# Where an expert's second half, its output and its gated product stand in each pair of attention heads

## The chip, the cores and the metric

The program runs on the 8 cores of one Trainium2 chip. Each core takes 4 of the 32 sequences, and no core talks to another. The metric is the device time of one execution in microseconds, which the slowest core sets. Engines: PE multiplies matrices, DVE (VectorE) and ACT (ScalarE) work on what PE leaves in its result banks (PSUM), POOL (GpSimd) takes small side jobs, and SP issues the DMAs.

## The reference

One transformer layer: attention with relative positions, and then a mixture of 8 experts, of which two count for each row.

```python
x = x + attention(layernorm(x), ...)      # 32 x 256 x 128, 16 heads of width 8
    q, k, v = split(x @ W_qkv + b_qkv); q = q / sqrt(8)
    score = q.k + q.rel_emb_k[clip(j - i, -64, 64) + 64]
    ctx = softmax(score) @ (v, and rel_emb_v[same index]); return ctx @ W_out + b_out
x = x + ffn(layernorm(x), ...)            # 8 experts, inner width 256
    weights = softmax of the two largest of x @ gate, 0 for the other six
    mult = silu(x @ w0[n]) * (x @ w1[n])  # every expert n
    return sum over n of weights[n] * (mult @ wo[n])
```

## The kernel before, in words

A core's attention is cut into 64 slots: 4 sequences, 2 halves of 128 query rows, 8 slots of 2 heads each. Every engine has its own program, written in a loop over pairs of slots; "pair 42" is slots 42 and 43. An engine works its own list strictly in the order written, and semaphores hold it where it needs another engine. So the place of a line in these five loops is all that sets the order.

What one pair does:

- **PE** makes the scores of its two slots (`scores_and_logits`, L554; L547 makes the relative logits of slots 6 and 7 ahead), into banks SA and SB, RB and PT. It transposes the exponentials of the *pair before* with two calls of `transposes` (L605), both into the single bank PT. I call them the first and the second transposes.
- **DVE** adds the bias and takes the row minimum (`head_logits`, L1010), once for each slot, with a copy of the logits between them (`take_logits`, L998).
- **ACT** runs `take_pT` (copies PT out, L869), `exps` (L854, two of them), `take_pT` and `exps` again. The second scores' logits need the bank PT back, so the next pair's scores wait for the second `take_pT`.

After every 8 slots PE adds the relative values: `value_products` (L622, bank GX) at the end of pairs 32, 40, 48, 56, 64, and `context` (L639, L642, GX) at the end of the pair after. Between the two DVE makes `own_rows` (`mown`, L1021) from GX. A few steps once in a sequence go through bank LX, by the tables PRE and POST: `XS` (L769: the transposed input of the experts, copied out by ACT at L910 and L914 and split by POOL at L447), `GATE` (L776), `CN_T` (L754), `OUT_PROJ` (L761), `VALUES` (L538), the stacks of queries and keys (L513, L501), and on DVE `residual`, `normalise_2` (L1056) and the gate's weights (`gate_weights`, L1085 and L1088).

From pair 28 on, each pair also carries one expert j of the 32 (4 sequences x 8):

- PE: `hidden(j, 0)` (six matmuls L665 to L667, bank H0) right behind the scores, `hidden(j, 1)` (bank H1) later in the pair, and `output(j - 1)` (L680, eight matmuls in the trace, bank GX; LX in the pairs that start with slot 2 of eight).
- ACT: `tanh(j)` (L876) on H0. DVE: `silu(j)` (L1092) which frees H0, `gated(j)` (L1098) which multiplies by H1 and frees it, `add_expert(j - 1)` (L1110, two instructions), which adds the output to the rows.

`hidden(j, 0)` waits for `silu(j - 1)`, `hidden(j, 1)` and `output(j - 1)` wait for `gated(j - 1)`. After pair 64 attention is over, and the last 13 experts follow one another (the tail), with an output two pairs behind its hidden halves.

Of the kernel before, what the change touches and what calls it, by code (L numbers as in the profile page):

```python
# [29 lines left out]
SL = 8  # L30
NU = NB * NC
NS = SL * NU
# [12 lines left out]

PRE = {"SUMS": (-16, 0), "NORM": (-14, 0), "ROWS_T": (-12, 0), "PROJECT": (-11, 0), "HI_LO": (-10, 0),
       "STACK0": (-8, 0), "STACK1": (-8, 0), "STACK2": (-6, 0), "STACK3": (-4, 0), "VALUES": (-9, 0)}
POST = {"CX0": (14, 0), "CX1": (22, 0), "CN_T": (23, 1), "OUT_PROJ": (24, 1), "NORM2": (25, 1), "XS": (26, 1),
        "GATE": (27, 1), "GATE_SUM": (28, 0), "WEIGHTS": (28, 1)}
EV_AT = 9  # L50
CTX_AT = (11,11)
# [11 lines left out]
HALVES = {}  # L63
# [5 lines left out]
def expert_bank(j, i):  # L69

    return i + 2 * ((j - J_TAIL) % 2) if j >= J_TAIL else i
# [10 lines left out]
WO_AT = {}  # L82
# [5 lines left out]
def output_bank(j):  # L88
# [2 lines left out]
    if j >= J_TAIL:  # L91
        return 2 * (j % 2)
    return 1 if WO_SLOT_OF[j] % SL == (EV_AT + 1) % SL else 0


def output_last(s):


    return s < NS and s % SL not in ((EV_AT - 1) % SL, (CTX_AT[0] - 1) % SL)


def heads_of(n):
# [21 lines left out]
def layer_program(nc, x, w_qkv, small, sel_in, ek_win, pick_in, w0, w1, wo, out):  # L124
    ctx = ExitStack()
    with ctx:
# [333 lines left out]
        def _(pe):  # L460
# [187 lines left out]
            def hidden(j, i):  # L648
                b, e = divmod(j, NE)
                o = HB[expert_bank(j, i)]  # L650
                before = last_in_bank(j, i)
                if j % NE == 0 and i == 0:
                    pe.wait_ge(s_xw_hi, b + 1)
                    pe.wait_ge(s_xw_lo, b + 1)
                    if j == 0:
                        pe.wait_ge(s_part, 16)
                if before is not None:
                    pe.wait_ge((s_ag, s_ug)[before[1]], before[0] + 1)
                elif o is SA or o is SB_:
                    pe.wait_ge(s_ttr, 2 * NS)  # L660
                elif o is H1:
                    pe.wait_ge(s_la, (FFN_SLOT - FFN_SLOT % 2 + LEAD) // 2)
                for m in range(NM):
                    cols, o_m = slice(P * m, P * m + P), o[:, S * m:S * m + S]
                    mm(o_m, w01_hi[:, i, e, cols], xw_hi[:, b % 2, :], start=True, stop=False)  # L665
                    mm(o_m, w01_hi[:, i, e, cols], xw_lo[:, b % 2, :], start=False, stop=False)  # L666
                    last = mm(o_m, w01_lo[:, i, e, cols], xw_hi[:, b % 2, :], start=False, stop=True)  # L667
                last.then_inc((s_h0, s_h1)[i], 1)

            def output(j):  # L670
                b, e = divmod(j, NE)
                k = output_bank(j)
                taken = (gx_taken, lx_taken, rb_taken)[k]
                free(taken)
                pe.wait_ge(s_ug, j + 1)
                if j == 0:
                    pe.wait_ge(s_wo_in, 64)
                for c in range(NC):
                    for m in range(NM):
                        last = mm(OUTB[k][:, D * c:D * c + D], act_of[j % RING][:, S * m + P * c:S * m + P * c + P],  # L680
                                  wo_sb[:, e, m, :], start=(m == 0), stop=(m == NM - 1))
                last.then_inc(s_wo, 1)
                taken.append((s_add, 2 * j + 2))
# [97 lines left out]
            for slot in range(0, SLOTS, 2):  # L781
                fill = FILL.get(slot, (0, 0, 0))
                keep_busy(fill[0], H0)
                scores_and_logits(slot)
                if 2 * slot in STACK:
                    stacks(STACK[2 * slot])
                for h in HALVES.get(slot, []):
                    hidden(*divmod(h, 2))
                if slot == CONST_SLOT:
                    far_rows()  # L790
                chain(2 * slot)
                keep_busy(fill[1], H0)
                if 2 <= slot < NS + 2:
                    transposes(slot - 2)
                if slot == CONST_SLOT:
                    far_out()
                chain(2 * slot + 1)
                if not output_last(slot):
                    for j in WO_AT.get(slot, []):
                        output(j)  # L800
                for h in HALVES.get(slot + 1, []):
                    hidden(*divmod(h, 2))
                chain(2 * slot + 2)
                keep_busy(fill[2], H0)
                if 2 <= slot < NS + 2:
                    transposes(slot - 1)
                chain(2 * slot + 3)
                if output_last(slot):
                    for j in WO_AT.get(slot, []):
                        output(j)  # L810
                if slot + 1 in EV:
                    value_products(EV[slot + 1])
                for part in CTX.get(slot + 1, []):
                    context(*part)
# [133 lines left out]
        def _(dve):  # L948
# [146 lines left out]
            def gated(j):  # L1095
                dve.wait_ge(s_ag, j + 1)
                dve.wait_ge(s_h1, j + 1)
                V.tensor_tensor(act_of[j % RING], act_of[j % RING], HB[expert_bank(j, 1)][:, :],  # L1098
                                ALU.mult).then_inc(s_ug, 1)
# [68 lines left out]
            for slot in range(0, SLOTS, 2):  # L1168
                if slot < NS:
                    head_logits(slot)  # L1170
                if output_last(slot - 2):
                    for j in WO_AT.get(slot - 2, []):
                        add_expert(j)
                if slot - 1 in EV:
                    own_rows(EV[slot - 1], 0)
                    own_rows(EV[slot - 1], 1)
                if slot + LEAD < NS:
                    take_logits(slot + LEAD)
                for b, g in STACK.get(2 * slot, []):
                    if g % 2 == 1:  # L1180
                        take_stack(b, g, (GX, LX)[g // 2])
                if slot < NS:
                    head_logits(slot + 1)
                chain(2 * slot)
                if slot == CONST_SLOT:
                    dve.wait_ge(s_far_ps, 2)
                    V.tensor_tensor(bout_far[:, :, :], LX[:, 0:NC * D].rearrange("p (c d) -> p c d", c=NC),
                                    bout_sb.unsqueeze(1).to_broadcast([P, NC, D]), ALU.add).then_inc(s_bout, 1)
                chain(2 * slot + 1)
                if not output_last(slot):  # L1190
                    for j in WO_AT.get(slot, []):
                        add_expert(j)
                for h in HALVES.get(slot, []):
                    silu(h // 2)
                chain(2 * slot + 2)
                for h in HALVES.get(slot + 1, []):
                    gated(h // 2)
                chain(2 * slot + 3)


# [64 lines left out]
```

## Time and profile before

| what | value |
|---|---|
| median of 3 runs (lowest, highest) | 263.95 us (263.31, 266.94) |
| the profiled execution's own time | 261.75 us |
| its span on the slowest core, core 4 | 259.2 us |
| spans of the eight cores | 254.3 to 259.2 us |
| busy share of core 4's span | PE 82%, weight loads 69%, DVE 69%, ACT 53%, POOL 17% |
| mean granted PE clock, eight cores | 0.941 to 0.970 |

The time holds the span and 2.55 us around it (261.75 - 259.2). Busy shares are means over stages: the stage with experts and attention runs from about 96 to 216 us of core 4's span, the tail behind it to 257.

### The profile page before, as it was taken

The numbers are of one execution on the slowest core, as the hardware profiler recorded it, in microseconds if no ns is written. First come the engines' busy times: TensorE is split into PE (matmuls) and PEld (weight loads), VectorE is DVE, ScalarE is ACT, GpSimd is POOL, SyncE is SP. The second block draws the span as 40 slices with busy tenths as digits, with TensorE's granted clock in tenths as the row PEclk, the third lists the DMA queues.
The fourth block names the chain that finished last, engine by engine and source line by source line (L and its number), as shares of the span: only waits on it lengthen the run. The fifth ranks groups of instructions, "written<-read, shape, count | busy, mean of one in ns | idle before, by whom it ended". The sixth has DMA issues, their size and how long they took to land.

```text
span 259.2 us, 7629 instructions; the slowest of 8 cores (254.3 to 259.2 us)
## 1 busy us (share of the span) xinstructions
PE 212.9 (82%) x2941; PEld 179.8 (69%) x2949; DVE 179.6 (69%) x599; ACT 138.4 (53%) x299; POOL 43.5 (17%) x60
## 2 busy tenths in 40 slices
PE   6661787896796898989878799889978998979994
PEld 1340554673674687788767797778868888979994
DVE  1561976636755579877967759686986677578984
ACT  1230679678557676766755547557744562232220
POOL 7141524222734110011101100000011000011000
PEclk9795599999999999999999799999997999999999
DMA  6957779879889737536663527746570000000000
GB/s 148 291 139 194 186 193 210 229 183 237 253 230 254 176 98 186 155 94 154 148 132 63 110 71 149 160 95 134 162 178 9 0 23 4 3 0 4 20 0 20
DMA packets 43699, 33.01 MB, mean 127 GB/s; under 512 B 1936, under 2 KB 43280, under 8 KB 43536
## 3 DMA queue, kind: packets, MB, share of 16 engines
q1 hardware_dynamic: 43232, 32.01, 49.9%
q10 hardware_dynamic: 432, 0.53, 0.9%
q8 instruction: 23, 0.38, 0.6%
q14 instruction: 12, 0.10, 0.1%
HBM read 18.38 MB, written 14.17 MB: 126 GB/s over the span
## 4 chain that ended last, share of the span: by engine, by line
PE 59%; DMA 12%; DVE 9%; ACT 9%; issue 9%; SPq 0%; DVEq 0%; ACTq 0%
PE pt_b L605 7%; DMA bias<-lscr 7%; PE gx_b L639 6%; PE h_b L665 5%; PE gx_b L680 4%; PE gx_b L622 4%; ACT prob L854 4%; PE h_b L667 4%; PE h_b L666 4%; DMA lscr<-lrow 3%; PE sa_b L554 3%; PE h_b L687 3%; PE rb_b L680 3%; PE gx_b L642 2%; ACT pT L869 2%
## 5 line engine op out<-in xcount | busy, mean ns | idle before, releaser
L854 ACT ACTIVATE prob<-sneg,nmax 128x256 f32<-128x256 f32 x128 | 57.7, 502 | 8.8 <-DVE nmax L1010 8.8
L869 ACT ACTIVATE pT<-pt_b 128x512 f32<-128x512 f32 x64 | 38.2, 596 | 38.7 <-PE pt_b L605 38.4
L1010 DVE CUSTOM_DVE_ANT_0 sneg<-sa_b,bias 128x256 f32<-128x256 f32 x64 | 24.5, 421 | 39.8 <-PE sa_b L554 28.8
L605 PE MATMUL pt_b<-small_sb,prob 128*128 128x128 f32 x256 | 41.4, 286 | 2.6 <-ACT pT L869 1.1
L605 PEld LDWEIGHTS pt_b<-small_sb,prob 128*128 128x128 f32 x256 | 30.1, 145 | 9.9 <-issue 7.7
L665 PE MATMUL h_b<-xw_hi,w_hi 128*128 128x256 f32 x104 | 33.9, 326 | 0.5 <-DVE ffn L1092 0.4
L667 PE MATMUL h_b<-xw_hi,w_lo 128*128 128x256 f32 x104 | 29.6, 285 | 0.0
L666 PE MATMUL h_b<-xw_lo,w_hi 128*128 128x256 f32 x104 | 29.5, 284 | 0.0
L554 PE MATMUL sa_b<-qk 32*128 32x256 f32 x64 | 16.6, 336 | 11.2 <-DVE nmax L1010 8.1
L1010 DVE CUSTOM_DVE_ANT_0 sneg<-sb_b,bias 128x256 f32<-128x256 f32 x64 | 24.3, 416 | 0.0
L639 PE MATMUL gx_b<-pT,val 128*32 128x128 f32 x512 | 21.7, 283 | 2.1 <-DVE mown L1021 2.1
L665 PEld LDWEIGHTS h_b<-xw_hi,w_hi 128*128 128x128 f32 x104 | 19.8, 190 | 3.3 <-DVE ffn L1092 1.2
L680 PE MATMUL gx_b<-wo_sb,ffn 128*128 128x128 f32 x160 | 21.5, 277 | 0.4 <-DVE resid L1110 0.4
L876 ACT ACTIVATE ffn<-h_b 128x512 f32<-128x512 f32 x26 | 15.3, 588 | 11.9 <-PE h_b L667 11.9
L1092 DVE SCALAR_TENSOR_TENSOR ffn<-ffn,h_b 128x512 f32<-128x512 f32 x26 | 17.7, 680 | 5.7 <-ACT ffn L876 5.5
L554 PEld LDWEIGHTS sa_b<-qk 32*128 32x128 f32 x64 | 9.8, 190 | 16.7 <-DVE nmax L1010 7.9
L680 PEld LDWEIGHTS gx_b<-wo_sb,ffn 128*128 128x128 f32 x160 | 19.4, 191 | 1.0 <-DVE resid L1110 0.9
L666 PEld LDWEIGHTS h_b<-xw_lo,w_hi 128*128 128x128 f32 x104 | 20.0, 192 | 0.0
L1021 DVE TENSOR_TENSOR mown<-gx_b,own 128x1024 f32<-128x1024 f32 x16 | 18.8, 1217 | 1.6 <-PE gx_b L622 1.6
L667 PEld LDWEIGHTS h_b<-xw_hi,w_lo 128*128 128x128 f32 x104 | 19.9, 191 | 0.0
L1098 DVE TENSOR_TENSOR ffn<-ffn,h_b 128x512 f32<-128x512 f32 x26 | 17.8, 686 | 0.8
L622 PE MATMUL gx_b<-pT,evt 128*32 128x64 f32 x768 | 12.4, 220 | 7.1 <-ACT pT L869 4.7
(160 smaller groups left out, 470.1 us busy)
## 6 DMA issues: line engine op xcount, KB each, us to landing
lscr<-lrow SPq DMA_DIRECT2D x32, 384.0 KB, 4.8
bias<-lscr SPq DMA_DIRECT2D x32, 384.0 KB, 5.8
lscr<-pT SPq DMA_DIRECT2D x4, 256.0 KB, 6.6
pT<-vscr SPq DMA_DIRECT2D x1, 1024.0 KB, 7.9
ffn<-w SPq DMA_DIRECT2D x4, 256.0 KB, 6.8
wo_sb<-w SPq DMA_DIRECT2D x4, 256.0 KB, 6.9
wo_sb<-wo SPq DMA_DIRECT2D x4, 256.0 KB, 5.7
resid<-x SPq DMA_DIRECT2D x4, 128.0 KB, 6.0
```

The lines of the kernel that those rows point to most:

```text
L554: return mm(SCORE[s % 2][:, S * i:S * i + S], qk[rows, b % 2, g, 0, P * c:P * c + P], qk[rows, b % 2, g, 1, :], start=True, stop=True)
L605: last = tr(PT[:, S * kc + P * i:S * kc + P * i + P], prob[:, s % 4, i, P * kc:P * kc + P], ident)
L622: last = mm(GX[32 * m:32 * m + 32, 64 * a:64 * a + 64], evt[:, c, at, :], pT[:, w % 2, kc, :, 4 * t:4 * t + 4], start=(k == 0), stop=(k == ...
L639: mm(GX[32 * m:32 * m + 32, P * g:P * g + P], val[:, b % 2, kc, 4 * g + m, :], pT[:, w % 2, kc, 4 * g + m, :], start=(kc == 0), stop=False)
L665: mm(o_m, w01_hi[:, i, e, cols], xw_hi[:, b % 2, :], start=True, stop=False)
L666: mm(o_m, w01_hi[:, i, e, cols], xw_lo[:, b % 2, :], start=False, stop=False)
L667: last = mm(o_m, w01_lo[:, i, e, cols], xw_hi[:, b % 2, :], start=False, stop=True)
L680: last = mm(OUTB[k][:, D * c:D * c + D], act_of[j % RING][:, S * m + P * c:S * m + P * c + P], wo_sb[:, e, m, :], start=(m == 0), stop=(m ...
L854: f(prob[:, s % 4, i, :], sneg[:, s % 2, i, :], ACT.Exp, bias=nmax[:, s % 2, i:i + 1], scale=-1.0).then_inc(s_exp, 1)
L869: f(pT[:, w % 2, :, h0:h0 + 5:4, :], PT[:, :].rearrange("p (c h q) -> p c h q", c=NC, h=2), ACT.Copy).then_inc(s_pt, 1)
L1010: V.tensor_tensor_reduce(out=sneg[:, s % 2, i, :], in0=SCORE[s % 2][:, S * i:S * i + S], in1=bias[:, q % 4, 2 * (s % 2) + i, col:col + S], ...
L1021: V.tensor_tensor(mown[:, 4 * half:4 * half + 4, :, :].rearrange("p a h (e q) -> p (a h) e q", e=4), GX[:, S * half:S * half + S].rearrang ...
```

## The change

1. PE: `hidden(j, 1)` moves from between the two transposes to behind the second, in every pair.
2. PE and DVE: `output(j - 1)` stands between the two transposes in every pair. Before, that was so in the pairs that start with slot 0 or 2 of eight; in those with slot 4 or 6 it came behind the second transposes, and its `add_expert` in the next pair. Now `add_expert` is in the same pair always, ahead of `silu(j)`.
3. DVE: `gated(j)` moves from the end of its pair into the next pair, behind the first `head_logits` and ahead of `own_rows` and `take_logits`.
4. `XS` moves half a pair ahead: on PE from behind the first transposes to ahead of them, on ACT its two copies from behind `exps` and `tanh` to ahead of `take_pT`.

```diff
-         ... "NORM2": (25, 1), "XS": (26, 1),
+         ... "NORM2": (25, 1), "XS": (26, 0),
...
-def output_last(s):
-    return s < NS and s % SL not in ((EV_AT - 1) % SL, (CTX_AT[0] - 1) % SL)
...  PE
-                if not output_last(slot):
-                    for j in WO_AT.get(slot, []):
-                        output(j)
-                for h in HALVES.get(slot + 1, []):
-                    hidden(*divmod(h, 2))
+                for j in WO_AT.get(slot, []):
+                    output(j)
                 chain(2 * slot + 2)
                 keep_busy(fill[2], H0)
                 if 2 <= slot < NS + 2:
                     transposes(slot - 1)
+                for h in HALVES.get(slot + 1, []):
+                    hidden(*divmod(h, 2))
                 chain(2 * slot + 3)
-                if output_last(slot):
-                    for j in WO_AT.get(slot, []):
-                        output(j)
...  DVE, behind head_logits(slot)
-                if output_last(slot - 2):
-                    for j in WO_AT.get(slot - 2, []):
-                        add_expert(j)
+                for h in HALVES.get(slot - 1, []):
+                    gated(h // 2)
...
-                if not output_last(slot):
-                    for j in WO_AT.get(slot, []):
-                        add_expert(j)
+                for j in WO_AT.get(slot, []):
+                    add_expert(j)
                 for h in HALVES.get(slot, []):
                     silu(h // 2)
                 chain(2 * slot + 2)
-                for h in HALVES.get(slot + 1, []):
-                    gated(h // 2)
                 chain(2 * slot + 3)
```

No instruction is added or taken away. PE in pair 42 before, from the first transposes (L605) to the context; L769 is `XS`, L680 `output`, the six rows from L665 `hidden(j, 1)`, L776 `GATE`:

```order
L605 MATMUL pt_b<-small_sb,prob 128x128 x4
L769 MATMUL lx_b<-small_sb,cn 128x128 x2
L680 MATMUL lx_b<-wo_sb,ffn 128x128 x4
L665 MATMUL h_b<-xw_hi,w_hi 128x256
L666 MATMUL h_b<-xw_lo,w_hi 128x256
L667 MATMUL h_b<-xw_hi,w_lo 128x256
...
L605 MATMUL pt_b<-small_sb,prob 128x128 x4
L776 MATMUL lx_b<-small_sb,xs 128x8 x2
L639 MATMUL gx_b<-pT,val 32x128 x8
```

PE in the same place now; the line numbers of the changed kernel are 6 lower here:

```order
L763 MATMUL lx_b<-small_sb,cn 128x128 x2
L599 MATMUL pt_b<-small_sb,prob 128x128 x4
L674 MATMUL lx_b<-wo_sb,ffn 128x128 x4
L599 MATMUL pt_b<-small_sb,prob 128x128 x4
L659 MATMUL h_b<-xw_hi,w_hi 128x256
L660 MATMUL h_b<-xw_lo,w_hi 128x256
L661 MATMUL h_b<-xw_hi,w_lo 128x256
...
L770 MATMUL lx_b<-small_sb,xs 128x8 x2
L633 MATMUL gx_b<-pT,val 32x128 x8
```

`XS` went ahead of the first transposes, and `hidden(j, 1)` behind the second. DVE from the gate's weights in pair 44 (L1088) into pair 46 before; L1092 is `silu`, L1098 `gated`, L1010 `head_logits`, L1110 `add_expert`:

```order
L1088 TENSOR_TENSOR wf<-wa,wb 128x16
L1092 SCALAR_TENSOR_TENSOR ffn<-ffn,h_b 128x512
L1098 TENSOR_TENSOR ffn<-ffn,h_b 128x512
L1010 ISA sneg,nmax<-sa_b,bias 128x256
L1010 ISA nmax 128x1
...
L1110 SCALAR_TENSOR_TENSOR resid<-gx_b,wf,resid 128x128 x2
L998 COPY lrow<-rb_b 128x384
```

DVE in the same place now (weights L1078, `add_expert` L1100, `silu` L1082, `head_logits` L1000, `gated` L1088, `take_logits` L988):

```order
L1078 TENSOR_TENSOR wf<-wa,wb 128x16
L1100 SCALAR_TENSOR_TENSOR resid<-gx_b,wf,resid 128x128 x2
L1082 SCALAR_TENSOR_TENSOR ffn<-ffn,h_b 128x512
L1000 ISA sneg,nmax<-sa_b,bias 128x256
L1000 ISA nmax 128x1
...
L1088 TENSOR_TENSOR ffn<-ffn,h_b 128x512
L988 COPY lrow<-rb_b 128x384
```

The two adds of the expert before went ahead of `silu`, and `gated` behind the first `head_logits` of the next pair.

## Rows read from the trace of the kernel before

**Rows 1.** The page, part 1: busy time, share of the span, instructions of each engine.

```profile
PE 212.9 (82%) x2941; PEld 179.8 (69%) x2949; DVE 179.6 (69%) x599; ACT 138.4 (53%) x299; POOL 43.5 (17%) x60
```

**Rows 2.** The view of cores: the two longest spans, mean granted clock.

```profile
core 3: 258.9 us, clock 0.941
core 4: 259.2 us, clock 0.952
```

**Rows 3.** Waits of PE, whole span of core 4: total us, times, longest.

```profile
PE gx_b L622 <- ACT pT L869: 4.7, 6, 0.8
PE lx_b L680 <- ACT xs L910: 4.0, 2, 2.0
...
PE lx_b L538 <- DVE cn L1037: 2.6, 2, 1.5
...
PE lx_b L513 <- issue: 1.4, 1, 1.4
...
PE lx_b L769 <- DVE cn L1056: 1.4, 1, 1.4
```

**Rows 4.** Timeline of core 4, pair 30: start, length, engine, line; idle time before.

```profile
102.70 0.60 PE L605 MATMUL pt_b<-small_sb,prob 128*128 128x128 f32 x4
...
103.33 0.60 ACT L869 ACTIVATE pT<-pt_b 128x512 f32<-128x512 f32 x1 [1.32 <-PE pt_b L605]
...
103.83 0.90 ACT L854 ACTIVATE prob<-sneg,nmax 128x256 f32<-128x256 f32 x2
...
104.63 0.58 ACT L876 ACTIVATE ffn<-h_b 128x512 f32<-128x512 f32 x1
...
105.11 0.59 ACT L869 ACTIVATE pT<-pt_b 128x512 f32<-128x512 f32 x1
...
105.84 0.35 PE L554 MATMUL sa_b<-qk 32*128 32x256 f32 x1 [0.25 <-ACT pT L869]
```

**Rows 5.** The same timeline in pairs 32 and 34.

```profile
107.10 0.62 PE L605 MATMUL pt_b<-small_sb,prob 128*128 128x128 f32 x4
...
111.01 1.55 PE L622 MATMUL gx_b<-pT,evt 128*32 128x64 f32 x96 [0.78 <-ACT pT L869]
...
112.48 0.38 PE L554 MATMUL sa_b<-qk 32*128 32x256 f32 x1
...
113.71 2.35 DVE L1021 TENSOR_TENSOR mown<-gx_b,own 128x1024 f32<-128x1024 f32 x2
...
116.36 0.64 PE L639 MATMUL gx_b<-pT,val 128*32 128x128 f32 x16
```

**Rows 6.** Windows view, 139 to 152 us, core 0, then core 4; clock third from last.

```profile
139.00:152.00 13.00, 10.98 (x222) 10.17 (x211) 8.92 (x31) 6.10 (x15) 0.73 (x1) 1.00 0.26 64
139.00:152.00 13.00, 10.98 (x209) 10.15 (x198) 7.40 (x25) 5.62 (x13) 0.73 (x1) 0.87 0.29 63
```

**Rows 7.** First scores: pair 42 on core 4, pair 44 on core 0 and on core 4.

```profile
139.70 0.38 PE L554 MATMUL sa_b<-qk 32*128 32x256 f32 x1
149.58 0.38 PE L554 MATMUL sa_b<-qk 32*128 32x256 f32 x1
151.17 0.38 PE L554 MATMUL sa_b<-qk 32*128 32x256 f32 x1
```

**Rows 8.** Groups by line, whole span: count, busy us, mean ns, idle before.

```profile
L1098 DVE TENSOR_TENSOR ffn<-ffn,h_b 128x512 f32<-128x512 f32 x26 | 17.8, 686 | 0.8
L1110 DVE SCALAR_TENSOR_TENSOR resid<-gx_b,wf,resid 128x128 f32<-128x128 f32 x40 | 12.0, 340 | 2.2 <-PE gx_b L680 2.1
L680 PE MATMUL gx_b<-wo_sb,ffn 128*128 128x128 f32 x160 | 21.5, 277 | 0.4 <-DVE resid L1110 0.4
```

**Rows 9.** Timeline of core 4: DVE's silu at the end of pair 44.

```profile
155.82 0.68 DVE L1092 SCALAR_TENSOR_TENSOR ffn<-ffn,h_b 128x512 f32<-128x512 f32 x1
```

**Rows 10.** Timeline of core 4: PE in pair 26.

```profile
90.36 0.66 PE L605 MATMUL pt_b<-small_sb,prob 128*128 128x128 f32 x4
91.13 0.33 PE L769 MATMUL lx_b<-small_sb,cn 128*128 128x128 f32 x1
```

More of the change, by code:

```diff
@@ L47 @@
        "STACK0": (-8, 0), "STACK1": (-8, 0), "STACK2": (-6, 0), "STACK3": (-4, 0), "VALUES": (-9, 0)}
-POST = {"CX0": (14, 0), "CX1": (22, 0), "CN_T": (23, 1), "OUT_PROJ": (24, 1), "NORM2": (25, 1), "XS": (26, 1),
+POST = {"CX0": (14, 0), "CX1": (22, 0), "CN_T": (23, 1), "OUT_PROJ": (24, 1), "NORM2": (25, 1), "XS": (26, 0),
         "GATE": (27, 1), "GATE_SUM": (28, 0), "WEIGHTS": (28, 1)}
```

## The prediction

> **What bounds the kernel now.** I read the page's busy shares first, then the spans of the cores, the waits of PE, and last the timeline pair by pair. PE is busy for 82% of the span [rows 1], but the matmuls overlap, so this is no sign that PE is full. The two longest spans, 258.9 and 259.2 us, lie on different cores with different clocks [rows 2], so what sets the end must be a cost that all cores share, plus each core's own luck with the clock.
>
> The waits of PE [rows 3] name five places. Value products wait for ACT's copy of the second transposes (4.7 us in 6 waits of up to 0.8). The output in bank LX waits for ACT's copy of the experts' input (two waits of 2.0). `VALUES` waits for DVE's `cn` (2.6 in two, the shorter 1.1 of them in pair 38). The stacks of pair 40 wait 1.4 with no releaser shown; by the code they need bank GX back, from an `add_expert` that DVE does only after the first scores of that pair. In the tail `XS` waits 1.4 for `normalise_2`.
>
> The pairs without such a step show something else. In pair 30, ACT is released by the first transposes (102.70) and then never stops: copy at 103.33, two exponentials, `tanh`, the second copy at 105.11, and 0.14 us after its end the next scores start at 105.84 [rows 4]. From the first transposes to the next scores that is 3.14 us, and all of it is ACT. Pair 30 stands here for five (28, 30, 44, 46 and 52) that run at this bound. What PE does between the two transposes matters there only if the second transposes come later than the end of `tanh`, 2.51 us behind the first (105.21 - 102.70).
>
> The Trainium skill (Perfetto Trace Analysis, Identifying the Most-Contended Engine) says to optimize the engine with the highest occupancy first. This change takes no work from any engine, so by that sentence alone the time would stay at 263.95; it is weighed below as a rival.
>
> **The change part by part.** Each item is an estimate for the whole run from the rows named; minus is time saved.
>
> *Light pairs: 0.* The output now waits for `gated`. From scores to the end of `head_logits` is 1.23 us (112.48 to 113.71 [rows 5]), `gated` takes 0.69 [rows 8], so the output starts at 1.96 behind the scores, with 0.04 to pass the signal. It takes 1.07 (21.5 us for 20 [rows 8]) and the second transposes end by 3.65 (0.62 long). ACT's `tanh` ends 2.51 behind the first transposes, which stand 1.26 behind the scores (105.84 to 107.10 [rows 4, 5]), so at 3.77. ACT is still the bound, with 0.12 to spare. `hidden(j, 1)` behind it fills PE while ACT copies. Bounds: -0.2 to +0.3 a pair.
>
> *Value products, pairs 32, 40, 48, 56, 64: -3.5.* They start 3.91 behind the first transposes (107.10 to 111.01 [rows 5]), since PE works through output, `hidden(j, 1)` and transposes first, and only then ACT copies. With `hidden(j, 1)` laid over the copy, only the chain of ACT is left: 3.14 [rows 4], so 0.77 each, 3.85 in all. In pair 56 DVE has `residual` and its statistics ahead of the `add_expert` that frees GX; I take 0.36 back. Bounds -2.5 to -3.9, the whole of the waits.
>
> *Pairs 38 and 40: -1.9.* `cn` is no longer behind `gated` and an `add_expert` (0.69 and two of 0.34 [rows 8]); the wait for it falls from 1.1 to about 0.5 and the last output no longer stands between `VALUES` and the next scores, -0.9 together. The stacks in pair 40 find GX free, since the add is now done a pair earlier, and wait for ACT's copy of `CN_T` alone: about 0.4 in place of 1.4, -1.0. Bounds -1 to -2.5, the waits that are there.
>
> *`XS`, pairs 42 and 58: -1.2.* ACT's two copies move ahead of `take_pT`, and the wait of 2.0 goes. A new one comes: `GATE` needs bank LX back from `add_expert(j - 1)`, which on DVE stands behind `head_logits` (1.23), `gated` (0.69), `own_rows` (2.35 [rows 5]), the logits' copy (about 0.45), the second `head_logits` (0.69) and takes 0.6: 6.0 behind the scores, where PE, after the output, the second transposes and `hidden(j, 1)`, is ready at about 4.9. So 1.1 of the 2.0 comes back, and 0.3 more because the first PT copy now stands behind the experts' input on ACT. -0.6 each; bounds 0 to -2.0 each.
>
> *The clock: -1.6.* After the wait of 2.0 in pair 42, core 4 shows 0.87 of the clock in this stretch and core 0 1.00 [rows 6]; both began the pair together, and core 4 begins the next 1.59 later (151.17 against 149.58 [rows 7]). Part of that stretch ran at 1.2 GHz of the two levels. Core 0 kept the clock over the same code, so a wait of 2.0 lies at the edge, and with 1.1 in its place I expect no drop. I count one drop regained for the core that then ends last. Bounds +1.6 to -3.2.
> The Trainium skill (TensorE: Matmul & The Clock Gate, Part 1) says that the array runs at half rate by default and that recent activity releases it. The trace agrees in that the half rate follows the long wait; by that rule two waits that remain could still cost 1.59 each.
>
> *Tail: -0.5.* `normalise_2` of the last sequence comes ahead of `gated` on DVE, 0.69 sooner [rows 8], for a PE that waits 1.4 there [rows 3]; POOL's step before it caps the gain. ACT's copies ahead of `tanh` delay an expert that has two pairs of slack. SP and POOL keep their order. Bounds 0 to -0.7.
>
> *What gets later.* Ahead of `context` in pairs 34 and 50, `own_rows` starts 0.69 later: 1.92 + 2.35 = 4.27, and `context` at 4.31 instead of 3.88 (112.48 to 116.36 [rows 5]): +0.42 each, **+0.8**. Bounds 0 to 1.4.
> In pairs 44 and 60 DVE has the gate's weights as well. `silu` ended at 156.50 [rows 9], 5.33 behind the scores at 151.17 [rows 7], just in time for the next `hidden(j, 0)`. Ahead of it now stand `gated` and `add_expert`, 0.69 and 0.6: +1.2 and, by the same sum, +1.1, **+2.3**. The ACT chain starts behind that `hidden`, so nothing hides it. Bounds 0 to 2.6.
> In pair 26 `XS` waits until 91.13 for ACT's copy of a stack, and the first transposes, at 90.36 before [rows 10], now queue behind it: 1.2 later, of which the filler matmuls behind them hide half: **+0.7**. Bounds 0 to 1.2.
> SP's bias loads start 0.69 later with the logits' copy; three pairs lie between them and their use, and in the stage with experts no wait of DVE is on a DMA. Taken as 0, up to 1.
>
> The sum: -3.5 - 1.9 - 1.2 - 1.6 - 0.5 + 0.8 + 2.3 + 0.7 = -4.9, with the terms unrounded -5.1. Span 259.2 - 5.1 = 254.1, the profiled execution 261.75 - 5.1 = 256.65. That execution is shorter than the median of the runs; in proportion, 256.65 / 261.75 x 263.95 = **258.8**.
>
> **The rivals.**
>
> *The losses don't bite.* If DVE reaches the next pair's work ahead of time where I let `silu` be late, the 2.3 and 0.7 and 0.8 go: 263.95 - 5.1 - 3.8 = 255. For it: DVE is busy only 69% [rows 1]. Against: in pair 44 its end fits the next `hidden` to 0.05 us.
>
> *Work kept, time kept.* The light pairs show ACT as the bound, no engine has less to do, and where a wait goes another engine's chain is next. If the value products gain half (1.75 of 3.5) and the clock falls again at the new waits, -5.1 + 1.75 + 1.6 = -1.75: 262.2. For it: the margin of 0.12 in the light pairs, and the new wait of 1.1. The skill's sentence on the most-contended engine goes this way; against it stand the 14.1 us of waits on PE in five kinds of place [rows 3].
>
> *`silu` is late everywhere: slower.* `gated`, 0.69, is now on DVE between scores and `silu`. In a light pair `silu` is done 4.45 behind the scores (3.77 for `tanh`, and 0.68 [rows 9]); the next scores come at 4.40 (1.26 + 3.14), take 0.38 [rows 5], and `hidden(j, 0)` follows at 4.78: 0.33 to spare. If DVE falls behind by more than that, by a late `add_expert`, every pair with an expert pays: 17 x 0.69 = 11.7, so -5.1 + 11.7 = +6.6, 270.6. For it: pairs 44 and 60. Against: DVE sits idle ahead of nearly all `head_logits`, waiting for the scores.
>
> **How the numbers follow.** The forecast has 0.55, the losses that don't bite 0.15, work kept 0.23, slower 0.07. My own sum has an error of some 2.5 us either way from the bounds (the largest, the clock and pairs 44 and 60). The range reaches from just under the first rival to just over the second, 254.3 to 262.8, and leaves out the slow case and a little on both ends. A kernel's change shows here from about 2%, that is 258.7 and 269.2; the forecast lies on the first of these, so its half and the first rival make 0.43 faster, the rest of the forecast and work kept 0.50 the same, 0.07 slower.
>
> **What would show it.** Right: value products that wait under 0.3 for `pT`; light pairs still 4.4 to 4.9 long; in pairs 42 and 58 no wait of the output for `xs`, and instead one of `GATE` for `add_expert`, with a full clock; `hidden(j, 0)` of pairs 46 and 62 waiting 1.1 to 1.3 for `silu`; `context` of pair 34 waiting for `mown`. Wrong: light pairs that grow by some tenths, with second transposes after `tanh`; the clock low in pairs 42 and 58 still; DVE waiting for bias DMAs in the stage.

## The result and the profile after

The changed kernel takes 260.51 us (median of 20 runs) where the kernel before takes 263.97 (20 runs): ratio 0.9863, interval 0.9838 to 0.9888. That is 3.5 us less, 1.7 more than the forecast of 258.8 and inside its range; by the bound of 2% it counts as no change. The profiled execution went from 261.75 to 257.92 us, the longest span from 259.2 to 256.0. Chips differ by a little, so below kernels are compared by their ratio to the kernel before, which ran beside each on the same chip. Where a profile has one die behind the other (`xs_late`, `weights_late`, `combo_shift`), only cores 4 to 7, the undisturbed die, are read.

The page's part 1 of the changed kernel, core 5, against [rows 1]: the shares rise because the span is shorter; the instructions are the same.

```profile
PE 215.6 (84%) x2949; PEld 181.0 (71%) x2949; DVE 179.1 (70%) x599; ACT 137.6 (54%) x299; POOL 43.5 (17%) x60
```

The view of cores, its longest and its shortest span, against [rows 2]:

```profile
core 5: 256.0 us, clock 0.940
core 6: 248.9 us, clock 0.971
```

The waits of PE, whole span of core 5 (total us, times, longest), against [rows 3]. Line numbers are 6 (PE) or 10 (ACT, DVE) lower than before.

```profile
PE h_b L659 <- DVE ffn L1082: 2.3, 3, 1.0
PE lx_b L532 <- DVE cn L1027: 1.9, 2, 1.5
PE gx_b L633 <- DVE mown L1011: 1.9, 2, 1.2
...
PE rb_b L541 <- issue: 1.3, 1, 1.3
...
PE lx_b L763 <- issue: 1.1, 1, 1.1
PE lx_b L770 <- DVE resid L1100: 1.0, 1, 1.0
...
PE lx_b L763 <- DVE cn L1046: 0.8, 1, 0.8
PE gx_b L616 <- ACT pT L859: 0.8, 1, 0.8
```

Value products (L616) wait 0.8 for `pT` instead of 4.7, and one time instead of six (the one left stands in pair 24, ahead of the first expert); the output's 4.0 for `xs` and the stacks' 1.4 are gone. In their place `hidden(j, 0)` waits 2.3 for `silu` (L1082; 1.04 in pair 46, 0.67 in pair 62 and 0.58 one pair on, where the kernel before has 0.39), and `GATE` (L770) 1.0 for `add_expert`. Two waits are new and have no releaser ("issue"; such waits are called stalls below): 1.1 ahead of `XS` and 1.3 in the logits beside the first scores.

The timeline of core 5 in pairs 32 and 34, against [rows 4, 5]:

```profile
109.03 0.35 PE L548 MATMUL sa_b<-qk 32*128 32x256 f32 x1 [0.42 <-ACT pT L859]
...
110.28 0.62 PE L599 MATMUL pt_b<-small_sb,prob 128*128 128x128 f32 x4
...
111.06 1.13 PE L674 MATMUL gx_b<-wo_sb,ffn 128*128 128x128 f32 x8 [0.16 <-DVE ffn L1088]
...
112.03 0.60 PE L599 MATMUL pt_b<-small_sb,prob 128*128 128x128 f32 x4
112.24 0.58 ACT L866 ACTIVATE ffn<-h_b 128x512 f32<-128x512 f32 x1
...
113.45 1.55 PE L616 MATMUL gx_b<-pT,evt 128*32 128x64 f32 x96
...
114.93 0.38 PE L548 MATMUL sa_b<-qk 32*128 32x256 f32 x1
...
116.76 2.35 DVE L1011 TENSOR_TENSOR mown<-gx_b,own 128x1024 f32<-128x1024 f32 x2
...
119.21 0.64 PE L633 MATMUL gx_b<-pT,val 128*32 128x128 f32 x16
```

The output starts 2.03 behind the scores (forecast 2.00), the second transposes end before `tanh` does (112.63 against 112.82), the value products start 3.17 behind the first transposes instead of 3.91, and `context` 4.28 behind the scores of pair 34 instead of 3.88.

Pair 26 on core 4, `XS` and the first transposes behind it, against [rows 10]:

```profile
92.32 0.44 PE L763 MATMUL lx_b<-small_sb,cn 128*128 128x128 f32 x2 [0.71 <-ACT qk L829]
92.60 0.60 PE L599 MATMUL pt_b<-small_sb,prob 128*128 128x128 f32 x4
```

The groups by line, core 5, against [rows 8] (count, busy us, mean ns, idle before): one instruction takes what it took, within 3%, and the output's extra wait is for `gated`.

```profile
L674 PE MATMUL gx_b<-wo_sb,ffn 128*128 128x128 f32 x160 | 22.4, 285 | 0.7 <-DVE ffn L1088 0.7
...
L1088 DVE TENSOR_TENSOR ffn<-ffn,h_b 128x512 f32<-128x512 f32 x26 | 17.8, 684 | 0.3
...
L1100 DVE SCALAR_TENSOR_TENSOR resid<-gx_b,wf,resid 128x128 f32<-128x128 f32 x40 | 12.0, 341 | 4.8 <-PE gx_b L674 4.8
```

Every pair, from its first scores to the next pair's. "Clean" is the shortest of the eight cores, which is free of stalls and of a low clock; the last columns are means of the eight.

| pairs | before, clean | after, clean | difference | forecast | before, mean | after, mean |
|---|---|---|---|---|---|---|
| 26 | 6.56 | 7.24 | +0.68 | +0.7 | | |
| 32, 48 | 6.63 each | 5.89 each | -0.74 each | -0.77 each | | |
| 34, 50 | 6.63 each | 7.03 each | +0.40 each | +0.42 each | | |
| 36 | 4.97 | 5.27 | +0.30 | 0 | | |
| 38 and 40 | 15.33 | 12.57 | -2.76 | -2.67 | | |
| 42 | 9.89 | 9.20 | -0.69 | -0.6 | 10.86 | 9.49 |
| 44 | 4.84 | 4.84 | 0 | 0 | 4.85 | 6.02 |
| 46 | 4.93 | 5.93 | +1.00 | +1.2 | 4.94 | 6.41 |
| 56 | 6.66 | 6.19 | -0.47 | -0.41 | | |
| 58 | 9.43 | 8.73 | -0.70 | -0.6 | 10.22 | 8.74 |
| 28, 30, 52, 54, 60 | 23.26 | 23.26 | 0 | 0 | | |
| all, 26 to 60 | 112.39 | 109.07 | **-3.32** | -3.08 | 115.08 | 111.28 |

Ahead of pair 26 the mean core needs 89.40 us before and 89.53 after; behind the scores of pair 62 it needs 52.61 and 51.85. So the gain is where the change is, and pair by pair nearly what was forecast. What is not as forecast is pair 44: 4.84 where nothing disturbs it, 6.02 in the mean. The timeline of core 5, pairs 42 and 44, against [rows 7]:

```profile
139.83 0.38 PE L548 MATMUL sa_b<-qk 32*128 32x256 f32 x1
...
142.76 0.41 PE L763 MATMUL lx_b<-small_sb,cn 128*128 128x128 f32 x2 [1.05 <-issue]
...
145.86 0.51 PE L770 MATMUL lx_b<-small_sb,xs 128*128 128x8 f32 x4
...
149.05 0.38 PE L548 MATMUL sa_b<-qk 32*128 32x256 f32 x1
...
150.74 0.36 PE L541 MATMUL rb_b<-ek,qk 32*128 32x192 f32 x1 [1.31 <-issue]
...
155.59 0.35 PE L548 MATMUL sa_b<-qk 32*128 32x256 f32 x1 [0.42 <-ACT pT L859]
```

The first stall costs nothing: pair 42 takes 9.22 here and 9.20 on cores without it, since `GATE` waits for DVE anyway. The second makes pair 44 6.54 long. The windows view, 139 to 152 us, core 0 and core 4 (granted clock third from last), against [rows 6]:

```profile
139.00:152.00 13.00, 11.14 (x210) 9.72 (x200) 8.48 (x31) 6.00 (x14) 0.73 (x1) 1.00 0.27 71
139.00:152.00 13.00, 11.00 (x151) 9.90 (x150) 8.04 (x29) 6.12 (x14) 0.73 (x1) 0.87 0.23 64
```

Core 4, where the stall ahead of `XS` took 1.78, still falls to 0.87 in pair 42; it alone does, where before five cores did (pair 42 of 11.4 instead of 9.9).

What the stalls stand beside is seen in the DMA view of core 5, first 145 to 148.4 us, then 148.4 to 149.5 (queue: packets, MB, share of 16 engines). q1 carries the logits' round trip through memory (`store_logits`, `load_bias`), q8 the instructions: 24 transfers of 16,384 bytes in the whole span.

```profile
q1 hardware_dynamic: 926, 0.70, 77.7%
...
q1 hardware_dynamic: 118, 0.08, 24.4%
q8 instruction: 1, 0.02, 5.3%
```

A transfer on q8 starts at 148.50, as the burst of q1 runs out, ends at 149.43, and PE goes on at 150.74, 1.31 later. The stacks' wait of [rows 3] and most waits of value products ahead of the first experts have no such transfer near; nearly all other PE stalls of 0.3 and more without a releaser, in every kernel here, end 1.2 to 1.7 us behind one. The Trainium skill (Trainium Architecture — The Big Picture, The software stack) says that the compiler lowers a program to instructions of 64 bytes. By that figure a block of 16,384 bytes holds 256 instructions, an estimate, and 24 blocks hold 6,144, not far from PE's 2949 matmuls and 2949 weight loads.

### The profile page after: what moved, and what is told of

The parts are those of the page before. It is cut to its first block, busy times and chain, and to the rows that moved or that the text cites. A ratio compares the mean times of both kernels' runs of the same rounds, so it can differ in the third digit from the quotient of the medians.

```text
span 256.0 us, 7637 instructions; the slowest of 8 cores (248.9 to 256.0 us)
## 1 busy us (share of the span) xinstructions
PE 215.6 (84%) x2949; PEld 181.0 (71%) x2949; DVE 179.1 (70%) x599; ACT 137.6 (54%) x299; POOL 43.5 (17%) x60
## 4 chain that ended last, share of the span: by engine, by line
PE 59%; DVE 16%; issue 10%; ACT 9%; DMA 5%; DVEq 0%; POOL 0%; SPq 0%; ACTq 0%; POOLq 0%
PE pt_b L599 6%; PE gx_b L633 6%; PE gx_b L674 5%; PE gx_b L616 5%; ACT prob L844 4%; PE h_b L659 4%; PE sa_b L548 3%; DVE sneg L1000 3%; PE h_b L660 3%; PE h_b L661 3%; PE gx_b L636 3%; DVE mown L1011 3%; DVE ffn L1088 3%; PE rb_b L674 3%; PE h_b L681 2%
## 5 line engine op out<-in xcount | busy, mean ns | idle before, releaser
L1000 DVE CUSTOM_DVE_ANT_0 sneg<-sa_b,bias 128x256 f32<-128x256 f32 x64 | 24.6, 421 | 41.3 <-PE sa_b L548 33.7
L599 PE MATMUL pt_b<-small_sb,prob 128*128 128x128 f32 x256 | 41.3, 286 | 2.3 <-ACT pT L859 2.2
L599 PEld LDWEIGHTS pt_b<-small_sb,prob 128*128 128x128 f32 x256 | 30.5, 147 | 8.8 <-issue 6.8
L1000 DVE CUSTOM_DVE_ANT_0 sneg<-sb_b,bias 128x256 f32<-128x256 f32 x64 | 24.3, 417 | 0.0
L674 PE MATMUL gx_b<-wo_sb,ffn 128*128 128x128 f32 x160 | 22.4, 285 | 0.7 <-DVE ffn L1088 0.7
L633 PE MATMUL gx_b<-pT,val 128*32 128x128 f32 x512 | 20.6, 274 | 1.9 <-DVE mown L1011 1.9
L674 PEld LDWEIGHTS gx_b<-wo_sb,ffn 128*128 128x128 f32 x160 | 20.3, 199 | 1.7 <-issue 1.7
L866 ACT ACTIVATE ffn<-h_b 128x512 f32<-128x512 f32 x26 | 15.3, 587 | 10.4 <-PE h_b L661 10.4
L1082 DVE SCALAR_TENSOR_TENSOR ffn<-ffn,h_b 128x512 f32<-128x512 f32 x26 | 17.7, 680 | 1.4 <-ACT ffn L866 1.4
L988 DVE COPY lrow<-rb_b 128x384 f32<-128x384 f32 x31 | 17.1, 551 | 1.5 <-PE rb_b L541 0.8
L1088 DVE TENSOR_TENSOR ffn<-ffn,h_b 128x512 f32<-128x512 f32 x26 | 17.8, 684 | 0.3
## 6 DMA issues: line engine op xcount, KB each, us to landing
lscr<-pT SPq DMA_DIRECT2D x4, 256.0 KB, 7.0
ffn<-w SPq DMA_DIRECT2D x4, 256.0 KB, 5.7
wo_sb<-w SPq DMA_DIRECT2D x4, 256.0 KB, 5.7
wo_sb<-wo SPq DMA_DIRECT2D x4, 256.0 KB, 5.7
```

Source lines behind the costliest of these rows:

```text
L599: last = tr(PT[:, S * kc + P * i:S * kc + P * i + P], prob[:, s % 4, i, P * kc:P * kc + P], ident)
L633: mm(GX[32 * m:32 * m + 32, P * g:P * g + P], val[:, b % 2, kc, 4 * g + m, :], pT[:, w % 2, kc, 4 * g + m, :], start=(kc == 0), stop=False)
L1000: V.tensor_tensor_reduce(out=sneg[:, s % 2, i, :], in0=SCORE[s % 2][:, S * i:S * i + S], in1=bias[:, q % 4, 2 * (s % 2) + i, col:col + S], ...
```

## The experiments

Ratios are to the kernel before on the same chip, of five rounds; "stage" is the mean over the cores from the scores of pair 26 to those of pair 62 (115.08 before, 111.28 after).

**XS alone (item 4 in the kernel before).**

```diff
-POST = {... "XS": (26, 1),
+POST = {... "XS": (26, 0),
```

> The kernel before with the move of XS alone (item 4 of the change). Theory A, the sum of waits: the output no longer waits 2.0 us for ACT's copy in pairs 42 and 58; there own_rows is not delayed by gated, so GATE waits for add_expert only until about 5.3 us behind the scores; the two pairs take about 8.6 and 8.2 us in place of 9.9 and 9.4, pair 26 loses 0.7, and the lost clock comes back: -1.3 - 1.3 + 0.7 - 1.6 = about -3.5 us against the kernel before, as much as the whole change. Rival B, the clock: everything that the change won is the clock after those two waits (1.59 a drop), so this edit alone gives the measured ratio of the change, 0.986, and the other items give nothing. Rival C: the wait of the output is replaced by that of GATE in full, and only pair 26 changes: +0.7 us.

Ratio 0.9828 (0.9774 to 0.9882), as much as the whole change. Pairs 42 and 58 fall to 8.61 (8.77 on one core) and 8.14, and none of them shows the low clock there any more. Pair 26 takes 7.24. Six of eight cores have a longer pair 40 (10.4 instead of 8.8, at a granted clock of 0.84), behind the stacks' wait of 1.43, which stays; in the kernel before that was one core. The stage is 112.03. By the ratio alone rival B of the expectation holds as well; the pairs decide against it, as their shortest lengths sum to 110.4 here and to 109.1 with the whole change.

**The change without XS.**

```diff
-POST = {... "XS": (26, 0),
+POST = {... "XS": (26, 1),
```

> The changed kernel with XS back half a pair, where it was before (items 1 to 3 of the change without item 4). Theory A: the waits of 2.0 us of the output return in pairs 42 and 58 (+0.6 each), a drop of the clock comes back with them (+1.6), pair 26 gets its 0.7 back: +2.1 us against the changed kernel, so still 1 to 2 us faster than the kernel before, by value products and pairs 38 and 40. Rival B, the clock: all the gain is gone and the time is that of the kernel before, ratio 1.00.

Ratio 1.0084 (1.0033 to 1.0134): 0.8% slower than the kernel before, which neither expectation had. So items 1 to 3 show their gain in pair lengths, and not in the time of this run. The pairs are as forecast (32 at 5.90, 38 at 5.67, 40 at 6.94), but pair 34 takes 7.03 to 11.03 and pair 42 11.1 to 14.4. The timeline of core 5, PE behind its two longest stalls in the stage:

```profile
113.68 0.58 PE L659 MATMUL h_b<-xw_hi,w_hi 128*128 128x256 f32 x1 [2.80 <-issue]
...
142.40 0.63 PE L599 MATMUL pt_b<-small_sb,prob 128*128 128x128 f32 x4 [1.79 <-issue]
```

Instructions done up to a time inside each stall tell where they are. The windows view from 0, core 5 of this kernel (the first bracket counts matmuls, the second weight loads):

```profile
0.00:112.00 112.00, 85.41 (x1190) 61.78 (x1190) 71.09 (x255) 67.28 (x146) 36.51 (x49) 0.91 0.72 200
0.00:141.60 141.60, 111.51 (x1561) 85.39 (x1561) 93.33 (x324) 84.84 (x184) 39.43 (x53) 0.92 0.65 181
```

The same view of the changed kernel, core 5, inside its two stalls of pairs 42 and 44:

```profile
0.00:142.20 142.20, 113.08 (x1561) 85.93 (x1561) 92.31 (x324) 84.62 (x184) 39.44 (x53) 0.90 0.67 180
0.00:149.90 149.90, 119.71 (x1686) 91.90 (x1686) 97.41 (x342) 89.06 (x194) 40.17 (x54) 0.91 0.66 176
```

In both kernels PE stalls behind its 1561st matmul, though the next one is a transpose (L599) in the one and `XS` (L763) in the other. So the stall goes by the place in the stream, not by what is done there. The places are 124 or 125 matmuls apart (1190 to 1561 is three steps), with as many weight loads: about 250 instructions, near the estimate of 256 for a block.

**`gated` back at the end of its own pair (item 3 undone).**

```diff
-                for h in HALVES.get(slot - 1, []):
-                    gated(h // 2)
...
                 chain(2 * slot + 2)
+                for h in HALVES.get(slot + 1, []):
+                    gated(h // 2)
```

> The changed kernel with gated(j) back at the end of its own pair on DVE (item 3 undone; hidden(j, 1) stays behind the second transposes). Theory A: item 3 is what the losses come from. own_rows starts 0.69 us sooner in pairs 34 and 50 (-0.4 each), silu ends 0.69 sooner in pairs 44 and 60 (-0.7 each), GATE's bank comes free 0.69 sooner in pairs 42 and 58 (-0.6 each); in the tail normalise_2 is behind gated again (+0.5): about -2.9 us against the changed kernel. DVE then waits for hidden(j, 1) ahead of the next head_logits, by 0.1 to 0.3 in light pairs, which ACT's chain hides. Rival C: that wait stands ahead of every head_logits, 17 pairs x 0.3 = +5 us against the changed kernel; the move of gated was needed.

Ratio 0.9839 (0.9792 to 0.9886), within the interval of the changed kernel. The pairs moved as theory A has it: 34 and 50 at 6.71, 42 and 58 at 8.61 and 8.14, 46 at 4.83 to 5.42, 60 at 3.90, light pairs not longer. The clean pairs sum to 105.30, 3.8 less. But pair 44 is 6.0 to 8.8 on seven cores, one core stalls 1.77 in pair 34, and the tail is 2.4 longer on most cores, with new stalls of 0.6 and 0.7 in its value products and `context` and 0.6 more of the wait for `normalise_2`. The mean stage is 2.6 shorter and the mean tail 2.2 longer: most of what the pairs gave, stalls took.

**The gate's weights half a pair later.**

```diff
-         "WEIGHTS": (28, 1)}
+         "WEIGHTS": (29, 0)}
```

> The changed kernel with the gate's weights on DVE behind silu, half a pair on (the table's entry WEIGHTS from (28, 1) to (29, 0)), which takes 1.3 us of work from between add_expert and silu in pairs 44 and 60. Theory A: hidden(j, 0) of pairs 46 and 62 no longer waits 1.0 and 0.7 us for silu: -2.0 us against the changed kernel, the whole of that loss, of which the clock's lot hides some in a single run. Rival: DVE is late there for another reason, and the wait moves to the next head_logits: 0.

Ratio 0.9732 (0.9672 to 0.9791), about 1.3% under the changed kernel. On cores 4 to 7 pair 46 takes 4.81 to 5.16 instead of 5.93, so most of the late `silu` of pair 44 was the weights' doing. Pair 44 itself stays at 5.9 to 7.5, and 0.8 in each of two pairs is half of 1.3%; the rest I can't place.

**PE's stream moved by 60 matmuls at the start.**

```diff
-BUSY = (9, 10)
+BUSY = (6, 10)
             keep_busy(BUSY[0])
+            for _ in range(63):
+                mm(PT[0:32, 0:64], zeros[:, 0:32], zeros[:, 0:64], start=True, stop=True)
```

> The changed kernel with PE's instruction stream moved by 60 matmuls: three of the first nine filler matmuls at the start go, 63 very short ones come (32 x 64), while PE waits for its first input. The stage with experts is word for word the same. In the changed kernel PE stalls on every core at the same two counts of matmuls, 1561 (ahead of XS in pair 42, 0.4 to 1.8 us) and 1686 (ahead of the first scores' logits of pair 44, 0.8 to 1.3 us), with no releaser shown, each time 1.3 to 1.7 us behind the end of a 16 KB transfer of the instruction queue. Theory A (PE runs out of loaded instructions at a fixed place of its stream): the stalls leave these two instructions; if they come again, it is 60 matmuls earlier in the kernel's text, in the value products of pair 40 and in pair 42 ahead of the second transposes' end, and there a load has more time. Pair 44 falls to 4.9 us, pair 42 to about 8.7; the time is about 2 us below the changed kernel, 258.5. Theory B (the stall belongs to what PE does there, a bank or a wait that the profile does not show): both stalls stay at the same instructions with the same lengths, the time stays at 260.5.

Ratio 0.9966 (0.9927 to 1.0004). The first scores of pairs 44 and 46 on core 2, which was 6.00 apart after:

```profile
150.68 0.38 PE L548 MATMUL sa_b<-qk 32*128 32x256 f32 x1
...
155.52 0.35 PE L548 MATMUL sa_b<-qk 32*128 32x256 f32 x1 [0.42 <-ACT pT L861]
```

4.84, and 4.84 or 4.85 on all eight cores: the stall has left pair 44, and theory B falls. Theory A was right on the place and wrong on the price: pair 42 takes 9.20 and not 8.7, and the time is 1.0% above the changed kernel's. The waits of PE without a releaser on core 0:

```profile
PE rb_b L541 <- issue: 3.9, 1, 3.9
PE h_b L659 <- issue: 2.8, 1, 2.8
...
PE lx_b L496 <- issue: 1.3, 1, 1.3
```

3.9 and 1.3 stand near 50 and 60 us, in the stage ahead of the experts, and 2.8 in pair 58, which takes 8.73 to 12.15. The stalls moved and grew (up to 4.9 near 50 us on another core).

**Half of the logits' round trip.** From the fifth pair on, two of the four rows of each store and load are left out, so their bias is old data.

```diff
-                sp.dma_start(lscr[q % 4, :, :, P:P + WIN], lrow[:, q % 3, :, :]).then_inc(s_lw[q % 4], 16)
+                n = 4 if q < 4 else 2
+                sp.dma_start(lscr[q % 4, :, 0:n, P:P + WIN], lrow[:, q % 3, 0:n, :]).then_inc(s_lw[q % 4], 16)
...
-                sp.dma_start(bias[:, q % 4, :, R:R + WIN], by_key(c, q % 4)).then_inc(s_br[q % 4], 16)
+                n = 4 if q < 4 else 2
+                sp.dma_start(bias[:, q % 4, 0:n, R:R + WIN], by_key(c, q % 4)[:, 0:n, :]).then_inc(s_br[q % 4], 16)
```

> The changed kernel with half of the logits' round trip left out from the fifth quarter of four on: only two of the four rows of each logits' store and bias load are moved, so the later slots' bias is partly old data. PE, DVE and ACT do what they did. Theory A (an instruction load of 16 KB waits behind the bias transfers, since in the changed kernel each late load starts where the burst of bias transfers ends): with bursts of half the bytes the loads come earlier, the stalls at 1561 and 1686 matmuls go or fall under 0.5 us in sum, pair 44 falls to 4.9 us, and the time is 1.5 to 2.5 us below the changed kernel. Theory B (the loads are late by themselves, the burst has no part): stalls of 0.4 to 1.8 and 0.8 to 1.3 us remain and the time stays within 0.5 us of 260.5.

Ratio 0.9684 (0.9622 to 0.9745), 1.8% under the changed kernel, with all pairs but 44 and 46 at the clean lengths after. Pair 44 takes 4.90 to 6.26, mean 5.62 (6.02 after); the stalls at 1561 are 0.52 or less, those at 1686 up to 1.04. So the bursts have a part in the late loads, but not the whole: a third of pair 44's excess went. Why a load starts late without a burst stays open, and so does most of the 1.8%: pair 44 gives 0.4 us of it, and the way to pair 26 another 0.6 in the mean.

**Three mends together.** `gated` as in the run above, the weights as in the run above, and `XS` of the first sequence back behind the first transposes.

```diff
+        XS = {k + (b == 0): b for k, b in XS.items()}
```

> The changed kernel with three places mended by what the single runs showed: gated at the end of its own pair, the gate's weights of pair 44 half a pair later, XS of the first sequence back behind the first transposes. By pair lengths: 26 back to 6.6 (-0.6), 34 and 50 at 6.7 (-0.3 each), 42 and 58 at 8.6 and 8.1 (-0.6 each), 46 at 4.85 (-1.1), 60 to 64 about -0.9. Theory A (each gain stands by itself): -3.5 to -4.4 against the changed kernel less what its stalls in pairs 42 and 44 keep (up to 2 us): 257 to 258. Rival C (what gated at the end costs ahead of the output eats it): light pairs grow by some tenths and the time stays at 259 to 260.

Ratio 0.9806 (0.9750 to 0.9862). Pairs 26 (6.57), 46 (4.83), 58 (8.14) and 60 (3.90) are as expected and light pairs do not grow. Pair 34 takes 9.2 to 12.1 on seven cores, with 2.3 to 3.6 of stall in it, and pair 44 5.8 to 8.0. Neither expectation had pair 34.

> The kernel with the three mends and PE's instruction stream moved by 60 matmuls, as in the run that moves the stream alone. If the stalls are a matter of the place in the stream and the mends add up, this has pair 44 at 4.9 and pair 42 at 8.6 and comes to 255 to 256.5, 1.5 to 2 us below the mends alone. If the stalls belong to the instructions, it equals the mends alone within 0.5 us.

With the move of 60 on top: ratio 0.9772 (0.9709 to 0.9835). Pairs 34, 42 and 44 at 6.71, 8.61 and 4.84 on cores 4 to 7, and pair 58 at 11.8 to 12.6 instead of 8.14.

**Moves of 72 and 84 from pair 20 on.** Four kernels: the changed one, the one before and the mended one moved by 72, and the mended one by 84 (30 for 26 below).

```diff
+for s_ in (16, 18, 20):
+    FILL[s_] = (0, 0, 2)
...
+                if slot in (16, 18, 20):
+                    for _ in range(26):
+                        mm(H0[0:32, 0:64], zeros[:, 0:32], zeros[:, 0:64], start=True, stop=True)
```

> The changed kernel with its stream moved by 72 matmuls from pair 20 on alone: in pairs 16, 18 and 20 two of four filler matmuls go and 26 very short ones come. The run that moved it by 60 at the start took the stalls out of pairs 42 and 44 and put others of 2.0 to 2.8 us into pair 58 and of 3 to 4 us into the stage before the experts. Between two places 120 to 125 matmuls apart, where a load is needed, PE spent 4.5 us or less than 5.5 ahead of nearly every stall seen and 5.9 or more elsewhere; a move by 72 leaves no such short stretch from 90 to 205 us (shortest 5.9, read from the run with half the bias). Theory A (a stall comes where PE runs through a block faster than the next one lands): no stall over 0.5 us in the stage, pair 42 at 9.2, pair 44 at 4.85, pair 58 at 8.7, and the time 257.5 to 258.8. Rival (no short stretch is needed, any block can be late): stalls of 1 to 3 us in other pairs, 260 to 262.

Ratio 0.9877 (0.9811 to 0.9943). Pair 44 is at 4.84 to 4.87 on all cores and pair 42 at 9.20, and five cores do the stage in 109.5 to 109.9, near the clean sum. But two cores stall 3.1 and 4.2 ahead of the value products of pair 56, and the longest span is one of theirs; also the added matmuls and what they move bring the mean core to pair 26 2.3 later. The rival's time, by theory A's pairs. The waits of PE on core 4, one without a stall in the stage, from 90 us on:

```profile
PE h_b L661 <- DVE ffn L1087: 2.4, 3, 1.1
PE lx_b L772 <- DVE resid L1105: 1.9, 2, 1.0
```

They hold the losses of the forecast, undisturbed. `GATE` waits for `add_expert` 1.0 in each of two pairs (forecast 1.1). `silu` is late by 1.14 ahead of pair 46 (forecast 1.2), by 0.67 ahead of pair 62 (forecast 1.1), and by 0.57 one pair on, which the forecast did not have.

> The kernel before with the same move by 72 from pair 20 on. It lets the two orders be compared at a stream that is moved alike. In the kernel before stalls were few (0.5 to 1.0 us at one place on some cores, pair 50). Theory A (few stalls to lose, its waits of value products and of XS give the loads time): within 1 us of the kernel before, 263 to 265. Rival (the place in the stream, not the order, made the difference between the two kernels): the kernel before gains or loses 2 us or more.

Ratio 0.9966 (0.9928 to 1.0004). Theory A: the kernel before neither gains nor loses. Pair 44 at 4.85 there as well, and its low clocks in pairs 40, 42 and 58 remain (stage 114.54). The stacks' wait of 1.43 stays ahead of its own instruction (1407 matmuls before it in the kernel before, 1479 here), where the stalls stay at a count: it is another kind of wait.

> The kernel with the three mends and the same move by 72 from pair 20 on. The mends alone left stalls of 2.2 to 2.5 us in pair 34 on most cores, 0.4 to 1.6 in pair 42 and 0.5 to 1.6 in pair 44. Theory A (each gain stands by itself): pairs 26, 34, 42, 44, 46 and 58 at 6.6, 6.7, 8.6, 4.85, 4.83 and 8.1, no stall over 0.5 us, and 254 to 256. Rival: stalls elsewhere, 258 to 260.

Ratio 0.9690 (0.9631 to 0.9749), 255.55 us: faster than both kernels, by 3.1% and 1.8%. Theory A. Six cores do the stage in 104.7 to 106.0, with no stall over 0.51 in it; cores 0 and 4 stall 3.2 and 2.9 in pair 56. Against the kernel before moved alike it is 2.8% (0.9690 to 0.9966). The longest span, and a core without that stall:

```profile
core 4: 252.8 us, clock 0.946
...
core 3: 245.2 us, clock 0.979
```

> As the move by 72, by 84 matmuls (30 short ones in each of the three pairs). Shortest stretch by the same reading 5.8, in other pairs. Theory A: as with 72 within 1 us. Rival (the stalls are a lottery of the place): the two differ by 2 us or more, with stalls that the one has and the other lacks.

Ratio 0.9728 (0.9680 to 0.9776). Pairs 34 to 60 have no stall on any core; pair 26 has stalls of 1.1 to 3.6 on all, pair 28 of 0.6 to 1.6 on most. So the two moves differ by little in the time, and by the rival in the places: which pair pays goes by the place in the stream.

## Why the prediction was right, and where it missed

That the time lies in the range shows little by itself: the range reached past two rivals, and 260.51 lies as far from the 262.2 of the second as from the forecast. The pairs decide. One sum was off: the terms, rounded or as worked out before rounding, add up to -4.9, and not to the -5.1 that was used; with -4.9 the forecast is 259.0.

- **Light pairs, 0:** right where nothing else moved: 28, 30 and 52 are unchanged (54 lost 0.16 and 60 gained 0.19), and the margin to `tanh` is 0.19 (112.63 to 112.82 in pair 32, and the same in 52) where 0.12 was worked out. Pair 36 grew by 0.30, which I had not counted: there the second transposes end 0.5 behind `tanh`, and 0.1 behind it before. That is a sign of being wrong that the prediction names, in a pair outside its five; why they end so late there was not followed.
- **Value products, -3.5:** right, 0.74 a pair for 0.77. Pairs 38 and 40, with one of them in, -2.76 for -2.67.
- **XS, -0.6 a pair:** right, -0.69 and -0.70, with the wait of `GATE` at 1.0 that was to come. The run of XS alone shows what it costs: without `gated` ahead of `own_rows` these pairs are another 0.6 shorter.
- **What gets later, +0.8, +2.3, +0.7:** right in pairs 34, 50, 26 and 46 (0.40 twice, 0.68, and a wait of 1.14 for 1.2). The second late `silu` was over-sized, 0.67 for 1.1. That it is `gated` and the weights that do it is shown by the two runs that put them back.
- **Tail, -0.5:** the wait there fell from 1.4 to 0.8. Behind pair 62, where one value product's -0.77 and the second late `silu`'s +1.1 are in as well, the forecast was -0.2 and the measurement -0.76; of the difference 0.4 is that second `silu`.
- **The clock, -1.6:** the step that missed in what it stood for. At its place it held: long pairs 40, 42 and 58 cost the mean core 1.96 before (ten cases of about 1.57) and 0.29 after. But pair 44 has 1.18 in the mean of its own now, and pair 46 on three cores another 1.2 at a granted clock of 0.76, 0.5 in the mean (below, the windows view of core 5, pair 46; clock third from last). So 1.67 was regained and about 1.65 given back, most of it in a pair for which the text had said 4.4 to 4.9. That is about what the time lies above the forecast, 1.7, as far as means over the cores can stand for a time that the slowest core sets. And the wait of 2.0 was not the edge: a wait of 1.43 is followed by the low clock in pair 40, on one core before and on six with `XS` alone.

```profile
155.60:162.70 7.10, 6.03 (x40) 5.62 (x40) 5.52 (x20) 3.66 (x9) 0.00 (x0) 0.76 0.61 140
```

- **What was overlooked:** the kernel before shows the instruction queue in its DMA rows and has a few such stalls (up to 1.0 in pair 50), and the prediction looked at neither. That the return is PE waiting for its own instructions is shown in so far as the stall follows the place in the stream when the order changes (1561) and when the stream is moved (60, 72, 84), and ends 1.2 to 1.7 us behind a transfer. Half of the bursts took a third of it. What starts such a transfer was not found.

Of the rivals, "`silu` late everywhere" is out (light pairs of 4.84), and so is "the losses don't bite": they came in pairs 26, 34, 46 and 50. "Work kept, time kept" comes as near in time as the forecast, and its clock did fall again, in pair 46; but the value products gained 0.74 a pair and not half of it. The Trainium skill's sentence on the most-contended engine (Perfetto Trace Analysis, Identifying the Most-Contended Engine) went this way: with no engine relieved, the clean pairs lost 3.3 us all the same and, with the three mends as well, 7.8 (112.39 to 104.6). Order and a moved stream together are worth 3.1% here.

## What to carry to other kernels

Compare two orders pair by pair on the core that has each pair at its shortest, then look at what lies above that: the first tells whether the mechanism is right, the second what disturbs it. Where PE waits without a releaser, count its instructions up to the stall on two cores or in two kernels; the same number on all of them means that the place in the stream is late. Fillers that move the stream then change the time: here moves by 60 to 84 made kernels between 1.2% faster and 1.0% slower, and where the stalls went was not foreseen. A moved step should be tried with the other moves taken back one by one: here `gated` back in its own pair gave the clean pairs 3.8 us, more than the 3.3 of the whole change, though stalls hid it in the time of that run.

## What the runs showed of the hardware

Blocks of 16,384 bytes come on the instruction queue during the execution, 24 of them, and PE stalled 0.4 to 4.9 us where one came late; many of the late ones started as a burst of 0.7 MB on another queue ran out. A stall of 1.8 or more often, and not always, had a stretch at a lower granted clock behind it: pair 42 on core 4 after (1.78, clock 0.87, +2.3 us), pair 34 on core 5 in the run without XS (2.80, clock 0.83 behind it, +4.0 us); three of seven cores with 2.3 to 3.6 in pair 34 of the mended kernel kept 1.00. The stall is then only part of what it costs.
